# Eps of six layer norms as a constant third group in the aggregate of the statistics

**Trace summary.** How to read it: one execution, slowest core, us unless ns; L and a number is a source line. 1 busy time by engine, 2 the same in 40 slices (tenths; PEclk the granted TensorE clock), 3 DMA queues, 4 the chain that set the end, 5 groups by cost and what they waited for, 6 DMA issues and landing times.

```text
span 116.5 us, 2186 instructions; the slowest of 8 cores (110.1 to 116.5 us)
## 1 busy us (share of the span) xinstructions
PE 106.2 (91%) x686; PEld 82.2 (71%) x686; DVE 57.1 (49%) x179; ACT 47.5 (41%) x101; POOL 29.7 (26%) x36
## 2 busy tenths in 40 slices
PE   4863999899999999998999979999999997989980
PEld 1453765887797899958999829949545877974670
DVE  3543174286665413446987254845552683234232
ACT  2205163645465743286772000889111424630110
POOL 0221081200000000159984069923011000002010
PEclk9995558999999999999999999988888888888885
DMA  2899699999999400000000000000000000000000
GB/s 59 113 268 194 186 358 350 323 311 321 365 332 349 194 6 0 0 0 6 0 3 0 0 0 8 0 0 0 0 0 0 6 0 3 0 0 0 6 0 23
DMA packets 2875, 11.01 MB, mean 95 GB/s; under 512 B 440, under 2 KB 1456, under 8 KB 2224
## 3 DMA queue, kind: packets, MB, share of 16 engines
q1 hardware_dynamic: 2720, 10.79, 30.4%
q10 hardware_dynamic: 144, 0.09, 0.3%
HBM read 10.81 MB, written 0.07 MB: 93 GB/s over the span
## 4 chain that ended last, share of the span: by engine, by line
PE 80%; DMA 6%; DVE 4%; issue 3%; SPq 2%; POOLq 1%; POOL 0%; DVEq 0%; ACT 0%; ACTq 0%
PE psum L325 44%; DMA xat_sb<-xat 6%; PE psum L551 5%; PE psum L496 5%; PE psum L549 5%; PE psum L480 3%; PE psum L669 3%; PE psum L570 2%; PE psum L345 2%; PE psum L734 2%; PE psum L527 2%; PE psum L339 1%; PE psum L562 1%; SPq L294 1%; PE psum L468 1%
## 5 line engine op out<-in xcount | busy, mean ns | idle before, releaser
L325 PE MATMUL psum<-warm_b 128*128 128x512 bf16 (+1 forms) x69 | 20.2, 437 | 1.9 <-DVE warm_b L830 1.5
L325 PEld LDWEIGHTS psum<-warm_b 128*128 128x128 bf16 x69 | 7.4, 110 | 9.8 <-issue 8.6
L1325 POOL TENSOR_TENSOR rstd<-ag,half_n 128x1 f32<-128x1 f32 x6 | 3.3, 555 | 42.4 <-DVE ag L809 42.4
L551 PE MATMUL psum<-v_l,p_l 128*128 128x65 f32 x48 | 9.7, 286 | 0.0
L549 PE MATMUL psum<-v_c,p_c 120*128 120x65 f32 x48 | 9.2, 276 | 0.0
L919 DVE TENSOR_REDUCE nmax<-psum 128x4 f32<-128x992 f32 x6 | 7.1, 1190 | 3.4 <-PE psum L480 3.3
L325 PE MATMUL psum<-hT,moe_sb 128*128 128x128 f32 (+1 forms) x68 | 8.3, 278 | 0.0
L549 PEld LDWEIGHTS psum<-v_c,p_c 120*128 120x128 f32 x48 | 8.0, 201 | 0.4
L325 PEld LDWEIGHTS psum<-hT,moe_sb 128*128 128x128 f32 (+1 forms) x68 | 7.8, 189 | 0.1
L551 PEld LDWEIGHTS psum<-v_l,p_l 128*128 128x128 f32 x48 | 7.7, 202 | 0.0
L1145 ACT ACT_TABLE_LOAD x5 | 6.4, 1283 | 2.3 <-DVE v L841 2.3
(11 more groups left out here) (231 smaller groups left out, 229.6 us busy)
## 6 DMA issues: line engine op xcount, KB each, us to landing
xat_sb<-xat SPq DMA_DIRECT2D x4, 512.0 KB, 10.3
ret_sb<-ret SPq DMA_DIRECT2D x1, 2048.0 KB, 26.0
xat_sb<-xat SPq DMA_DIRECT2D x1, 1280.0 KB, 13.6
down_sb<-down SPq DMA_DIRECT2D x1, 1152.0 KB, 21.1
moe_sb<-moe SPq DMA_DIRECT2D x1, 1104.0 KB, 15.9
moe_sb<-moe SPq DMA_DIRECT2D x1, 1024.0 KB, 17.9
rows_sb<-rows SPq DMA_DIRECT2D x1, 632.0 KB, 12.5
ffn_sb<-ffn SPq DMA_DIRECT2D x1, 512.0 KB, 12.2
```

The lines of the kernel that those rows point to most:

```text
L325: return mm(out, w, m, start=True, stop=True)
L551: last = mm(out, p_l[u % 2][:, at:at + S], v_l[a][:, 4 * u + j, :], start=False, stop=True, skip_group_check=True)
```

**Old kernel.**

| | before |
|---|---|
| time, median of 3 runs | 115.25 us (114.97 to 115.34) |
| the profiled execution, span of its slowest core | 116.5 us (cores 110.1 to 116.5) |
| PE busy | 106.2 us, 91% |
| DVE busy | 57.1 us, 49% |
| ACT busy | 47.5 us, 41% |
| POOL busy | 29.7 us, 26% |
| chain that ended last, by engine | PE 80%, DMA 6%, DVE 4%, issue 3% |
| granted TensorE clock, mean of core 3 | 0.883 |
| granted TensorE clock, 82.6 to 88.2 us | 0.81 on cores 2 and 3, 1.00 on the others |

**Computes.**

```python
def _layernorm(x, axis=-1, eps=1e-05):
    m = jnp.mean(x, axis=axis, keepdims=True)
    v = jnp.var(x, axis=axis, keepdims=True)
    return (x - m) / jnp.sqrt(v + eps)
...
    x = x + _L0_attn_ref(_layernorm(x), ...)              # linear attention
    x = x + _L0_xattn_ref(ctx_1024, _layernorm(x), ...)   # 16 heads; its own norms of context, latents and output
    x = x + _L0_ffn_ref(_layernorm(x), ...)               # 32 experts, top 8
    x = x + _L1_attn_ref(_layernorm(x), ...)              # retention, 8 heads, group norm
    x = x + _L1_xattn_ref(ctx_1024, _layernorm(x), ...)   # 8 heads
    x = x + _L1_ffn_ref(_layernorm(x), ...)               # ternary weights, 512 wide
```

**Change tried.** The statistics of six norms are written into tiles that are three numbers wider than what `bn_stats` fills. The last three are set once at the start: count 0, mean 0, and D * eps as the sum of squared deviations. `bn_aggr` takes all groups, so that the variance comes out as v + eps, and the addition is dropped; GpSimd reads `ag[:, 1:2]`. The signal `ln_var` moves to the aggregate, and the subtraction of the mean waits for it. FEED keeps its addition, since it needs the variance with and without eps.

```diff
-        st, ag, rstd = sb("st", [128, 12]), sb("ag", [128, 3]), sb("rstd", [128, 2])
+        st, ag, rstd = sb("st", [128, 6]), sb("ag", [128, 3]), sb("rstd", [128, 2])
+        st_eps, st_twice, st_two = sb("st_eps", [128, 9]), sb("st_twice", [128, 9]), sb("st_two", [128, 15])
...
-            def statistics(src, eps, keep=None):
-
-                V.bn_stats(st[:, 0:6], src).then_inc(s["v_link"], 1)
+            def statistics(src, stats, keep=None):
+
+                V.bn_stats(stats[:, 0:6], src).then_inc(s["v_link"], 1)
                 links[0] += 1
                 if keep is not None:
                     V.tensor_copy(keep, src).then_inc(s["res_ok"], 1)
                 dve.wait_ge(s["v_link"], links[0])
-                return moments(st[:, 0:6], eps)
-
-            def moments(stats, eps):
-                link(V.bn_aggr(ag[:, 0:2], stats))
-                return V.tensor_scalar(ag[:, 2:3], ag[:, 1:2], eps, None, ALU.add)
-
-            twice = EPS * EPS / (1 + EPS)
-
-            def centre(src):
+                return V.bn_aggr(ag[:, 0:2], stats[:])
+
+            def centre(k, src):
+                dve.wait_ge(s["ln_var"], k + 1)
                 V.tensor_scalar(xn[:], src, ag[:, 0:1], None, ALU.subtract)
...
+            for t, width, eps in ((st_eps, 9, EPS), (st_twice, 9, EPS * EPS / (1 + EPS)), (st_two, 15, EPS * EPS / (1 + EPS))):
+                V.memset(t[:, width - 3:width - 1], 0.0)
+                V.memset(t[:, width - 1:width], D * eps)
...
-            moments(st[:], twice).then_inc(s["ln_var"], 1)
-            centre(res[3][:])
+            V.bn_aggr(ag[:, 0:2], st_two[:]).then_inc(s["ln_var"], 1)
+            centre(XATT1, res[3][:])
...
-            statistics(bank(2, D), EPS, keep=res[4][:]).then_inc(s["ln_var"], 1)
-            centre(res[4][:])
+            link(statistics(bank(2, D), st, keep=res[4][:]))
+            V.tensor_scalar(ag[:, 2:3], ag[:, 1:2], EPS, None, ALU.add).then_inc(s["ln_var"], 1)
+            V.tensor_scalar(xn[:], res[4][:], ag[:, 0:1], None, ALU.subtract)
...
-                P.tensor_tensor(rstd[:, 0:1], ag[:, 2:3], half_n[:], ALU.pow).then_inc(s["ln_rstd"], 1)
+                P.tensor_tensor(rstd[:, 0:1], ag[:, 1:2], half_n[:], ALU.pow).then_inc(s["ln_rstd"], 1)
```

More of the change, by code:

```diff
@@ L804, in statistics, with norm @@
                 dve.wait_ge(s["v_link"], links[0])
-                return moments(st[:, 0:6], eps)
-            def moments(stats, eps):
-                link(V.bn_aggr(ag[:, 0:2], stats))
-                return V.tensor_scalar(ag[:, 2:3], ag[:, 1:2], eps, None, ALU.add)
-            twice = EPS * EPS / (1 + EPS)
-            def centre(src):
+                return V.bn_aggr(ag[:, 0:2], stats[:])
+            def centre(k, src):
+                dve.wait_ge(s["ln_var"], k + 1)
                 V.tensor_scalar(xn[:], src, ag[:, 0:1], None, ALU.subtract)
-            def norm(k, src, eps=EPS, keep=None):
-                statistics(src, eps, keep).then_inc(s["ln_var"], 1)
-                centre(src if keep is None else keep)
+            def norm(k, src, stats=st_eps, keep=None):
+                statistics(src, stats, keep).then_inc(s["ln_var"], 1)
+                centre(k, src if keep is None else keep)
                 dve.wait_ge(s["ln_rstd"], k + 1)
@@ L844, in _ @@
             dve.wait_ge(s["x_in"], 16)
-            statistics(x[:], EPS).then_inc(s["ln_var"], 1)
-            centre(x[:])
+            statistics(x[:], st_eps).then_inc(s["ln_var"], 1)
+            centre(LINEAR, x[:])
             dve.wait_ge(s["ctx_in"], 16)
@@ L957, in _ @@
             dve.wait_ge(s["la_out"], 1)
-            norm(XATT0, bank(0, D), twice, keep=res[0][:])
+            norm(XATT0, bank(0, D), st_twice, keep=res[0][:])
             V.tensor_scalar(hT[:], bank(3, S), gk[:, 0:1], vec("b_l0"), ALU.mult, ALU.add).then_inc(s["h_ok"], 1)
@@ L963, in _ @@
             dve.wait_ge(s["at_out"], 1)
-            statistics(bank(2, D), EPS).then_inc(s["ln_var"], 1)
+            statistics(bank(2, D), st_eps).then_inc(s["ln_var"], 1)
+            dve.wait_ge(s["ln_var"], OUTNORM + 1)
             V.scalar_tensor_tensor(out=xn[:], in0=bank(2, D), scalar=ag[:, 0:1], in1=row("g_o0"), op0=ALU.subtract,
@@ L1091, in row_statistics @@
             def row_statistics(i, g, c):
-                return V.bn_stats(st[:, 6 * i:6 * i + 6], res[3][:, c])
+                return V.bn_stats(st_two[:, 6 * i:6 * i + 6], res[3][:, c])
             for step in (means, group_centre, squares):
```

**Estimate beforehand.** The prediction took the retention norm's serial chain to bind, and TensorE's own work at the cross attentions and experts. 115.25 - 0.27, with a little of the rival and the last norm, gave 115.0 us, range 114.6 to 115.4.

**After the run.** Run time went down by 0.62%.

| | before | after |
|---|---|---|
| time, median of 14 runs each | 115.11 us | 114.47 us |
| ratio of the undisturbed runs | | 0.9938 (95% interval 0.9915 to 0.9961) |
| profiled execution, span of the slowest core | 116.5 us | 113.0 us |

The two profiled spans say less than the ratio, since two cores of the profiled execution of before ran the last third at a granted clock of 0.81, which no core after did.

What follows compares the result with a forecast made beforehand.

Steps and rivals of the forecast that it cites:

- What the change saves in one norm: From aggregate to power: without the addition the power follows 0.28 us sooner, less about 0.015 for the wider aggregate, leaving 0.27 us.
- The norm ahead of the retention: Fourth norm, aggregate at 67.35 us, on the chain that ends last: dropping the addition gives its whole 0.27 us.
- The norm of the second cross attention: At 82.59 us for 9.36 us, TensorE's own gapless work bounds; up to 0.1 us may come on cores with full clock.
- The norm of the first cross attention: At 17.74 us for 2.66 us, the chain is TensorE's own gapless work; the norm fits in beside it and gives little.
- The norms of the output and of the experts: Among five norms giving little; at the experts (50.45 us for 1.96) TensorE's gapless work, partly fixed warming matmuls, bounds.
- The rival that the power and the subtraction slow each other: Fourth norm: power now falls under VectorE's 0.28 us subtraction; mutual slowing would lose most of 0.27 us; one chance in four.
- The feared earlier fall of TensorE's clock: Slowest cores, clock 0.81 from 82.6 us: denser stretch brings the fall earlier, giving 115.7 us; slower by over 0.3%: chance 0.09.

**Why the prediction fell short.**

The main cause of the measured 0.71 us is that the norms of the two cross attentions were on the path as well as the one ahead of the retention, the only one that the prediction let count: up to three norms gave about a quarter of a microsecond each, against 0.25 us forecast in all. From the start of the statistics to the start of VectorE's write of the turned tile hT the traces have 2.76 us before and 2.51 after at the second cross attention, 2.77 and 2.52 at the retention, both on every core at full clock, and 2.65 and 2.40 at the first cross attention on the cores where the diagonal ends last. With the constant group at the two cross attentions alone, and as many VectorE instructions as before, the kernel took 0.9958 of the time of before (0.9928 to 0.9988), which is 0.48 us, with these two stages shorter (the first of them on seven of the eight cores). How much of its 0.25 us the first cross attention gives on the slowest core isn't pinned: it was 0.15 on the slowest core of the profiled execution after.

- **What the change saves in one norm.** Predicted 0.27 us, from the distance between the starts of aggregate and addition, less 0.015 for the wider aggregate. Measured 0.24 us (0.58 us from aggregate to power before, 0.34 after). The mechanism was right and the size a little off: the power follows the end of the aggregate, which with 0.19 us is 0.04 us longer than the addition (0.15) whose place it takes. End to end would have been the distance to take.
- **The norm ahead of the retention.** Predicted on the path with its whole gain: it was, with 0.25 us. The same chain of power, diagonal and turn stands there before and after.
- **The norm of the second cross attention.** Predicted to give at most 0.1 us, since the chain showed 9.36 us of TensorE's work without a gap. This step failed: it gave 0.25 us on every core at full clock. The reading came from a core with a granted clock of 0.81, where the warming matmuls take longer and do outlast the norm: the turn came 0.75 us after the diagonal, and in the changed kernel with two warming matmuls fewer ahead of the experts' norm the two cores at that clock still took 3.35 us for this stage. On a core at full clock TensorE finished its matmuls at 86.13 us, stood for the signal of the statistics, and the turn came 0.14 us after the diagonal was done. The last four warming matmuls were themselves started by the norm, so that a sooner signal moved them as well. By the Trainium skill, "Perfetto Trace Analysis", section "Optimization Strategy", one finds the gaps on the engine and the instruction that updates the semaphore behind each; on this core that gap was only 0.05 us long, while the stage became 0.25 us shorter.
- **The norm of the first cross attention.** Predicted to give nothing, from the same core's unbroken 2.66 us. For that core the reading may hold: its matmuls ended just as the turn began, 0.15 us after the diagonal, so two things bound at once. This step failed in taking it for all cores: on a core whose clock was back at full (2.4 GHz) by 18 us TensorE waited 0.70 us for the diagonal, and there the stage fell from 2.65 to 2.40 us. On a core still at half clock (1.2 GHz) at that point it was 2.50 after. On two cores before and three after it was 2.76 to 2.78, since GpSimd was still at work on wv_lo there and the power had to wait for that.
- **The norms of the output and of the experts.** Predicted to give nothing behind a fixed number of warming matmuls: confirmed. With these two alone shortened their stage stayed at 4.95 us. With two of the eight warming matmuls taken out the changed kernel does it in 4.52 us, the kernel before in 4.91, so the norms' gain is there and hidden.
- **The rival that the power and the subtraction slow each other.** Given one chance in four: the power took 0.57 us before and after beside a subtraction of 0.28 and 0.30. It pulled the forecast the wrong way.
- **The clock.** The feared earlier fall of TensorE's clock didn't come: the time is below before by 0.71 us, and no core of the profiled execution after had the 0.81 in its last third. Nothing shows that the change is why. On the two slow-clocked cores of before the 0.81 stood from about 76 us on, and not only from 82.6, where the prediction has it.

The sum so becomes 0.25 + 0.25 + 0.25 us, less 0.04 us by which two other stages came out longer, which is 0.71; on a core where the first cross attention gives only 0.15 it is 0.61. Both lie in the measured 0.45 to 0.98.

**What to carry to other kernels.**

A chain that shows one engine without a gap doesn't prove that the engine binds: look at when its input became ready. If that is the usual hand-over distance ahead (0.14 us here) or if a piece of the stretch waited on a signal of the same chain, a shorter chain can move it, as far as the engine's own work leaves room. Look also at whether the next engine of the chain is free: here GpSimd, at work on something else, left cores at 2.78 us with the shorter norm as without it. Read this on several cores and at each level of the clock, since a core with a lowered clock can hide a wait that the others have. Filler work of a fixed amount is fitted to the wait it fills, and after the wait is shortened it has to be cut again: here two matmuls were worth 0.04 us before the change and 0.43 after it.

**What the runs showed of the hardware that was not expected.**

- VectorE pauses at one place of its instruction stream, with nothing visible waited for. Ahead of one diagonal it stood 0.40 us; with four one-column fills at the start of the kernel, and the small tile that they fill, it stood 0.04, and the stage fell from 14.73 to 14.37 us on all eight cores. Such a shift (0.36 us) is larger than what a norm gave (0.25 us), and in an experiment that changes the number of instructions it can pass for the effect under test; with the count kept the stage stayed at 14.70 to 14.74 us. The time of the kernel with the four fills did not fall with the stage (1.0002 of before, 0.9968 to 1.0036). What causes the pause isn't shown here. The Trainium skill, "Runtime: NRT & Kernel Launch", section "Instruction fetch mechanics", says that instructions come in blocks by the sequencer's own DMA queue and that crossing a block is mostly hidden; no run here shows whether this pause is such a crossing, but if it is, it wasn't hidden.
- Early in the kernel the granted clock stands at half for a stretch on most cores (0.50 on core 3 of the kernel before from 16 to 18 us, 1.00 on its core 5 from 18 us on, 1.00 on its core 7 all the way from 10 to 22 us), at a place that differs from core to core. It decides whether TensorE or the norm ends last at the first cross attention: with the diagonal ready at 19.11 us and the clock at half until 20, the turn came at 20.24 and the stage took 3.67 us.
- GpSimd's wide subtraction (wv_lo, 128 x 512) slows VectorE beside it: the subtraction of the mean took 0.50 to 0.56 us there (core 7 before and after) and 0.28 to 0.30 elsewhere, and a conversion of one row of 120 numbers (mrow) took 1.07 us on core 5 before and 0.20 us on core 3 after, where wv_lo had just ended. GpSimd's power on one column didn't do this (0.28 and 0.30 us for the subtraction). Here, too, nothing shows the cause.
